# Sixteen attention heads without a loop, and the next head's q and k in slots 0, 1, 8 and 9

### What is the reference?

```python
q, k, v = x @ Wq, x @ Wk, x @ Wv                       # 16 heads of 64
logits = einsum('bhqd,bhkd->bhqk', q, k) + causal + pos_bias
probs = softmax(logits / dh)
attn = einsum('bhqk,bhkd->bhqd', probs, v) -> concat @ Wo + bo
x = x + layernorm(attention(layernorm(x)))
x = x + layernorm(moe(layernorm(x)))                   # shared expert + 8 experts, top 2 gated
```

### What does the change do?

All sixteen heads are written out on every engine. The projection of the next head's q and k moves to slots 0, 1, 8, 9 (that of head 0, batch 1, ahead of the slots), the later output projection of each batch by two slots, and the transposes of the inverse sums by one. The 32 bit copies of q and k have four places, in x_sb, and x is loaded a second time in the last head. The split of Wqk for a head is done at slot 10, two heads ahead.

```diff
-    WO = [12, 16]
+    WO = [12, 18]
-    TURN = [6, 10]
+    TURN = [7, 11]
-    QK = [2, 3]
+    QK = [0, 1]
...
-        iteration(0, 0, False)
-        with engine.Fori(1, PAIRS) as m:
-            iteration(m * 2 - 1, m, True)
-            iteration(m * 2, m, False)
-        iteration(H - 1, PAIRS, True)
+        for h in range(H):
+            iteration(h, (h + 1) // 2, h % 2 == 1)
...
-        qk_raw = [sb(f"qk_raw{i}", [P, W]) for i in range(NC)]
+        qk_raw = [[x_sb[:, (b * NC + k) * CH:(b * NC + k + 1) * CH, :].rearrange("p t d -> p (t d)") for k in range(NC)]
+                  for b in range(B)]
...
                 place_q(h, 1)
+                if last:
+                    for c in range(NCH):
+                        load_x(c)
...
-                if s == 0 and carried and not last:
-                    split_wqk(h + 1)
...
-                if s == 1 and not carried:
-                    pool.wait_ge(qk_psum, 2 * B)
-                    split_wqk(1)
+                if s == 10 and h + 2 < H:
+                    split_wqk(h + 2)
...
-                if not (isinstance(h, int) and h == 0 and b == 0):
-                    act.wait_ge(qk_lo, h * (2 * B) + 2 * b + half + 1 - NC)
-                act.activation(qk_raw[half][:], shared_ps[:], ACT.Copy).then_inc(qk_raw_ready, 1)
+                if h:
+                    act.wait_ge(qk_lo, (h - 1) * (2 * B) + 2 * b + half + 1)
+                act.activation(qk_raw[b][half], shared_ps[:], ACT.Copy).then_inc(qk_raw_ready, 1)
...
-                if s == S + LAG_DVE - 1:
-                    dve.wait_ge(acc_added, (PAIRS - 1) * B * NC + NC)
-                    moments(acc, 0, QB)
                 if s in WO_SLOT:
                     if s == max(WO_SLOT):
                         add_normed(0)
                     add_pair(PAIRS, *WO_SLOT[s])
+                    if WO_SLOT[s] == (0, NC - 1):
+                        dve.wait_ge(acc_added, (PAIRS - 1) * B * NC + NC)
+                        moments(acc, 0, QB)
```

More of the change, by code:

```diff
@@ L92, in transformer_block, with shared_uses, in_order @@
     QK_SLOT = {QB * b + QK[half]: (1, b, half) for b in range(B) for half in range(NC)}
-    FIRST_QK = {0: (0, 1, 0), 1: (0, 1, 1)}
     def qk_at(h, s, last):
-        first = FIRST_QK if isinstance(h, int) and h == 0 else {}
-        return [] if last else [(h + n, b, half) for n, b, half in ([first[s]] if s in first else [])
-                                + ([QK_SLOT[s]] if s in QK_SLOT else [])]
+        return [(h + QK_SLOT[s][0], *QK_SLOT[s][1:])] if s in QK_SLOT and not last else []
     TAIL = max(WO_SLOT) + 1
[L103 to L109, removed]
+    def shared_uses(h):
+        qk = [(s, "qk", h + n, b, half) for s, (n, b, half) in QK_SLOT.items() if h < H - 1]
+        wo = [(t % S, "wo", (h + 1) // 2 - 1, b, c) for t, (b, c) in WO_SLOT.items() if (t < S) == (h % 2 == 1) and h > 0]
+        assert len({u[0] for u in qk + wo}) == len(qk + wo)
+        return sorted(qk + wo)
     def half_of(odd):
         return slice(DH, P) if odd else slice(0, DH)
-    def in_order(engine, iteration):
-        iteration(0, 0, False)
-        with engine.Fori(1, PAIRS) as m:
-            iteration(m * 2 - 1, m, True)
-            iteration(m * 2, m, False)
-        iteration(H - 1, PAIRS, True)
+    def in_order(iteration):
+        for h in range(H):
+            iteration(h, (h + 1) // 2, h % 2 == 1)
     def own_and_carried(slots, s, h, odd=None):
@@ L225, in transformer_block, with turned @@
         banks = [score_ps[:, r * W:(r + 1) * W] for r in range(4)]
-        def turned(bank):
-            return trans_ps[bank][0:CH, P:2 * P]
+        def turned(bank, m):
+            return trans_ps[bank][0:CH, m * P:(m + 1) * P]
         moe_out = [shared_ps[:], out_ps[:], banks[0], banks[1]]
@@ L436, in _ @@
             load_v(0, 0)
-            in_order(sp, iteration)
+            in_order(iteration)
             load_inv(H - 1, 1, 0, PAIRS, True)
@@ L506, in split_wqk @@
             def split_wqk(h):
-                if not (isinstance(h, int) and h < 2):
+                if h:
                     pool.wait_ge(qk_psum, h * (2 * B))
@@ L553, in split_qk @@
                 pool.sem_inc(pool_passed, 1)
-                pool.tensor_copy(k_hl[b][:, 0, cols], qk_raw[half][:]).then_inc(qk_hi, 1)
+                pool.tensor_copy(k_hl[b][:, 0, cols], qk_raw[b][half]).then_inc(qk_hi, 1)
                 pool.wait_ge(qk_hi, n + 1)
                 pool.sem_inc(pool_passed, 1)
-                pool.tensor_tensor(k_hl[b][:, 1, cols], qk_raw[half][:], k_hl[b][:, 0, cols],
+                pool.tensor_tensor(k_hl[b][:, 1, cols], qk_raw[b][half], k_hl[b][:, 0, cols],
                                    ALU.subtract).then_inc(qk_lo, 1)
@@ L632, in _ @@
             take_bias(0, 0)
+            split_wqk(1)
             split_v(0, 0)
@@ L637, in iteration @@
                     slot(h, s, not (isinstance(h, int) and h == 0), isinstance(h, int) and h == H - 1, m, odd)
-            in_order(pool, iteration)
+            in_order(iteration)
             def split_wfc(e, i):
@@ L745, in _ @@
                 copy_v(t)
+            evacuate_qk(0, 1, 0)
+            evacuate_qk(0, 1, 1)
             def exp(h, s):
@@ L777, in split_hi @@
                             act.sem_inc(act_passed, 1)
-                            copy_inv(n, ib, ic, k % 2)
+                            copy_inv(n, ib, ic, k % 2, m)
                     act.activation(pT_hi[c][:, CH * g:CH * g + m, q * P:(q + 1) * P],
@@ L791, in copy_other, with copy_inv @@
                 act.activation(o_pair[b][c][half_of(odd), :], out_ps[half_of(not odd), :], ACT.Copy).then_inc(o_copied, 1)
-            def copy_inv(h, b, c, bank):
+            def copy_inv(h, b, c, bank, m):
                 if not (isinstance(h, int) and h == 0):
@@ L797, in copy_inv @@
                     act.sem_inc(act_passed, 1)
-                act.activation(inv_row[:, b * NC + c, :], turned(bank), ACT.Copy).then_inc(inv_evac, 1)
+                act.activation(inv_row[:, b * NC + c, :], turned(bank, m), ACT.Copy).then_inc(inv_evac, 1)
             def slot(h, s, carried, last, m, odd):
@@ L814, in iteration @@
                     slot(h, s, not (isinstance(h, int) and h == 0), isinstance(h, int) and h == H - 1, m, odd)
-            in_order(act, iteration)
+            in_order(iteration)
             def normalise_moe_in(b):
@@ L832, in _ @@
                     act.wait_ge(inv_psum, 1)
-                    copy_inv(H - 1, *TURN_SLOT[s], G_HEAD % 2)
+                    copy_inv(H - 1, *TURN_SLOT[s], G_HEAD % 2, 0)
             normalise_moe_in(0)
@@ L1021, in iteration @@
                     slot(h, s, not (isinstance(h, int) and h == 0), isinstance(h, int) and h == H - 1, m, odd)
-            in_order(dve, iteration)
+            in_order(iteration)
             def add_normed(b):
@@ L1029, in add_normed @@
                 inverse_std(1, lo, hi)
+                for c in range(NC):
+                    dve.wait_ge(x_loaded[NC * b + c], 32)
                 dve.tensor_tensor(shift[:, lo:hi], mv[:, lo:hi, 0], rstd[:, lo:hi], ALU.mult)
@@ L1245, in _, with wait_shared @@
             pe.wait_ge(nT_ready, NCH)
[L1248 to L1256, removed]
+            for half in range(NC):
+                pe.wait_ge(qk_raw_ready, NC + half)
+                project_qk(0, 1, half)
+            def wait_shared(h, s):
+                uses = [u for u in shared_uses(h) if u[0] < s] or (shared_uses(h - 1) if h else [])
+                if not uses:
+                    pe.wait_ge(qk_raw_ready, 2 * B)
                     return
-                else:
-                    _, kind, n, b, part = shared_uses(not odd)[-1]
-                    n = h - 1 + n
+                _, kind, n, b, part = uses[-1]
                 if kind == "qk":
@@ L1263, in wait_shared @@
                 else:
-                    pe.wait_ge(acc_added, (m - 1) * (B * NC) + b * NC + part + 1)
+                    pe.wait_ge(acc_added, n * (B * NC) + b * NC + part + 1)
             def scores(h, s):
@@ L1285, in scores, with turn_inv @@
                 last.then_inc(scores_ready, 1)
-            def turn_inv(h, b, c, bank):
+            def turn_inv(h, b, c, bank, m):
                 pe.wait_ge(inv_ready, h * (B * NC) + b * NC + c + 1)
                 t = QB * b + CH * c
-                return pe.transpose(turned(bank), row_inv[:, t:t + CH], ident[:])
+                return pe.transpose(turned(bank, m), row_inv[:, t:t + CH], ident[:])
             def transpose_probs(h, s, g, turns=()):
@@ L1302, in transpose_probs @@
                     for n, _, b, c in turns:
-                        turn_inv(n, b, c, k % 2)
+                        turn_inv(n, b, c, k % 2, min(CH, i + 1 - CH * g))
                 for j in range(CH * g, min(CH * (g + 1), i + 1)):
@@ L1349, in fillers @@
                 for _, _, b, c in own_and_carried(WO_SLOT, s, h, odd):
```

(8 more changed lines are left out.)

### What did one profiled run look like?

One profiled execution on the slowest core, in us unless ns is written; L12 is line 12 of the kernel. 1 busy time (PEld: TensorE's weight loads), 2 busy tenths in 40 slices (PEclk: granted clock), 3 DMA queues, 4 the chain that ended last, 5 costly groups with the idle time before them and its releaser, 6 DMA issues.

```text
span 949.6 us, 17627 instructions
## 1 busy us (share of the span) xinstructions
PE 792.6 (83%) x4244; PEld 642.2 (68%) x4244; DVE 697.1 (73%) x1564; ACT 635.7 (67%) x1404; POOL 415.4 (44%) x451
## 2 busy tenths in 40 slices
PE   3748799789899799989988979988647999999993
PEld 2636677667677677767766767777436787777772
DVE  5428587688678677858768856878667888898886
ACT  3338677677677777867767767787435776777763
POOL 2448654256236435535425623641332244444422
PEclk9979999999899999989999989999957999999997
DMA  7753334423343333333432334332200311111101
GB/s 253 267 165 73 79 76 104 90 61 81 87 94 78 88 79 84 73 83 74 104 84 62 83 84 94 78 80 54 56 22 1 114 68 66 67 66 66 45 1 44
DMA packets 61691, 79.01 MB, mean 83 GB/s; under 512 B 37312, under 2 KB 46656, under 8 KB 58304
## 3 DMA queue, kind: packets, MB, share of 16 engines
q1 hardware_dynamic: 61344, 77.84, 32.1%
q10 hardware_dynamic: 288, 0.59, 0.3%
HBM read 35.22 MB, written 9.63 MB: 47 GB/s over the span
## 4 chain that ended last, share of the span: by engine, by line
PE 49%; issue 16%; DVE 14%; ACT 9%; POOL 6%; DMA 2%; ACTq 1%; DVEq 1%; POOLq 0%; SPq 0%
PE out_ps L1325 9%; PE score_ps L1282 9%; PE trans_ps L1306 7%; DVE pT_lo L971 5%; ACT probs L754 4%; PE shared_ps L1339 3%; PE score_ps L1194 3%; PE trans_ps L1194 3%; PE score_ps L1196 3%; PE score_ps L1195 2%; DVE score_ps L958 2%; PE trans_ps L1195 2%; PE trans_ps L1196 2%; PE shared_ps L1194 2%; ACT pT_hi L779 2%
## 5 line engine op out<-in xcount | busy, mean ns | idle before, releaser
L958 DVE CUSTOM_DVE_ANT_0 score_ps<-score_ps,bias 128x128 f32<-128x128 f32 (+7 forms) x256 | 194.6, 760 | 112.1 <-PE score_ps L1282 74.5
L779 ACT ACTIVATE pT_hi<-trans_ps 128x512 fp32r<-128x512 f32 (+3 forms) x384 | 186.2, 485 | 94.7 <-PE trans_ps L1306 86.8
L1306 PE MATMUL trans_ps<-ident,probs 128*128 128x128 f32 x1152 | 196.3, 282 | 47.6 <-DVE pT_lo L971 46.2
L971 DVE TENSOR_TENSOR pT_lo<-trans_ps,pT_hi 128x512 fp32r<-128x512 f32 (+3 forms) x384 | 204.0, 554 | 42.9 <-ACT pT_hi L779 41.8
L754 ACT ACTIVATE probs<-score_ps,row_min 128x128 f32<-128x128 f32 (+7 forms) x256 | 189.4, 740 | 46.2 <-DVE row_min L958 42.7
L1282 PE MATMUL score_ps<-k_hl,q_hl 128*128 128x512 f32 (+2 forms) x768 | 193.2, 360 | 9.4 <-ACT probs L754 7.6
L1306 PEld LDWEIGHTS trans_ps<-ident,probs 128*128 128x128 f32 x1152 | 140.6, 144 | 84.0 <-DVE pT_lo L971 61.7
L1282 PEld LDWEIGHTS score_ps<-k_hl,q_hl 128*128 128x128 f32 x768 | 133.3, 192 | 33.8 <-ACT probs L754 15.2
L1325 PE MATMUL out_ps<-pT_hi,v_hl 128*128 128x512 f32 (+2 forms) x384 | 153.5, 403 | 1.1 <-DVE normed L993 1.1
L1081 DVE TENSOR_TENSOR pT_lo<-probs,pT_hi 128x512 fp32r<-128x512 f32 x144 | 132.9, 949 | 24.9 <-ACT pT_hi L846 15.0
L853 ACT ACTIVATE probs<-score_ps,layer_bias_T 128x512 f32<-128x512 f32 x144 | 97.9, 686 | 56.2 <-PE score_ps L1196 52.1
(11 more groups left out here) (128 smaller groups left out, 1295.9 us busy)
## 6 DMA issues: line engine op xcount, KB each, us to landing
q_hl<-k_hl SPq DMA_DIRECT2D x64, 256.0 KB, 3.4
k_hl<-k_hl SPq DMA_DIRECT2D x32, 512.0 KB, 4.3
v_scratch<-probs SPq DMA_DIRECT2D x16, 512.0 KB, 4.1
v_raw<-v_scratch SPq DMA_DIRECT2D x32, 256.0 KB, 4.0
inv_all<-inv_scratch SPq DMA_DIRECT2D x64, 128.0 KB, 3.3
bias_all<-gate_scratch SPq DMA_DIRECT2D x8, 1024.0 KB, 4.9
v_raw<-in_Wfc SPq DMA_DIRECT2D x8, 256.0 KB, 4.9
bias<-in_Wproj SPq DMA_DIRECT2D x8, 256.0 KB, 5.4
```

The costliest lines, as they stand in the source:

```text
L779: act.activation(pT_hi[c][:, CH * g:CH * g + m, q * P:(q + 1) * P], trans_ps[k % 2][:, 0:m * P].rearrange("p (m q) -> p m q", q=P), ACT.Co ...
L958: dve.tensor_tensor_reduce(out=ps, in0=ps, in1=bias_b[b][:, T - n:T], scale=1.0, scalar=3e38, op0=ALU.add, op1=ALU.min, accum_out=row_min[ ...
L971: dve.tensor_tensor(pT_lo[c][dst], trans_ps[k % 2][:, 0:m * P].rearrange("p (m q) -> p m q", q=P), pT_hi[c][dst], ALU.subtract).then_inc(p ...
L1306: last = pe.transpose(trans_ps[k % 2][:, o:o + P], probs[s % 4][:, j * P:(j + 1) * P], ident[:])
```

### How fast was the old version?

| what | value |
|---|---|
| median of 3 runs | 956.51 us (953.32 to 960.61) |
| the profiled execution's own time | 951.58 us |
| its span | 949.6 us |
| mean granted TensorE clock | 0.948 |
| busy PE / DVE / ACT / POOL | 792.6 / 697.1 / 635.7 / 415.4 us |
| chain of waits: PE / issue / DVE / ACT / POOL | 49% / 16% / 14% / 9% / 6% |

### What happened to the run time?

New time over old: 0.9672, so faster.

The changed kernel takes 925.68 us, median of 4 runs (924.71 to 928.18); the kernel before, beside it, 957.92 us (953.32 to 960.61). The ratio is 0.9672, 95% interval 0.9627 to 0.9717: 3.3% faster, inside the forecast range. The profiled execution took 928.18 us (span 926.4 us), the slowest of its four; the profiled one of before, 951.58 us, was among the fastest of its kernel. So the two spans differ by 23.2 us where the medians differ by 32.2 us.

The account below looks back on a forecast made before the run. TensorE was taken to set the pace, VectorE and ScalarE close behind, with VectorE standing at each jump back. 956.5 - 28 (jumps) - 10 (move of q and k) - 2 (head 1) + 2 (tail) gave about 919 us, range 907 to 933.

Parts of the forecast that it names:

- The jump back: At the loop's six jumps, VectorE stands with inputs ready; writing out removes 4.6 us each, 28 us in all.
- a crossing with and without a jump: PE from slot 15's scores to slot 2's: 10.9 us across the jump back, 6.9 us from head 14 to 15.
- The strongest way to the other side: Straight code's first fetch stalls every head crossing by 4.0 us or more: about 975 us; given little chance (slower 0.04).
- The move of q and k: Projections moved to slots 0, 1, 8, 9: 1.3 us net gain for each pair of heads, 10 us in all.
- gaps of 0.5 us in the slots 0, 1, 8 and 9: About 0.5 us of waiting for pT_lo in each of these slots, into which the moved projections partly fall.
- Head 1: No longer waits for the split of Wqk behind GpSimd's shaping of the biases: about 2 us gained.
- The tail: Loses about 2 us, since the moments and last inverse sums come one to two slots later.

### Why was the prediction right, and where its terms were off?

**The jump back was the gain, and it was VectorE's.** The kernel became 3.3% faster because VectorE no longer jumps back to the start of a loop body every two heads. The forecast took 28 us for six jumps of the loop, read from VectorE standing with its inputs ready and from a crossing with and without a jump. With VectorE alone written out the kernel took 924.17 us against 956.33 us, 32.2 us less; with everything but VectorE written out it took 958.73 us, nothing less. That is 5.4 us for each of six jumps in the medians. The traces give 4.7 us: with VectorE alone written out a pair of heads takes 72.6 us, and heads 2 to 14 together 472.3 us in place of 500.5 us. The forecast's 28 us agree with the trace that they were read from, but that was a run of 951.58 us, 5 us below its kernel's median, and by the medians the term was 4 us too small. Kernels in which VectorE jumps with two heads in an iteration scatter by 7 to 11 us between runs, the one with VectorE written out by 0.6 us (4 runs); that the length of the stalls is what varies fits this, but is not shown.

What VectorE waits for behind the jump is its code; the traces show this by two readings. The first is the time between an engine's branch and the next instruction of its queue. In the kernel before, the queues of TensorE, ScalarE, GpSimd and SyncE (which issues the DMAs) went on within about 0.3 us at each of the six jumps, VectorE's after 3.5 to 4.1 us. The branch at the jump (L117) and the first instruction behind it, 212 to 598 us (five jumps; nanoseconds of one, then start of the first and of the last):

```profile
L117 POOLq COMPARE_BRANCH  x5: 45/45/45, 245.9 to 554.2; - x5
L117 POOLq FUSED_REGOPS  x5: 50/50/50, 246.1 to 554.4; - x5
...
L117 ACTq COMPARE_BRANCH  x5: 45/45/45, 249.4 to 557.7; - x5
...
L117 ACTq FUSED_REGOPS  x5: 68/68/68, 249.6 to 557.9; - x5
L117 DVEq COMPARE_BRANCH  x5: 63/63/63, 249.7 to 558.0; - x5
L117 DVEq FUSED_REGOPS  x5: 85/85/85, 253.7 to 562.1; - x5
```

The second is the instruction packets that the DMA engines move, in the same stretch: first the kernel before, then the one with VectorE alone written out:

```profile
q14 instruction: 25, 0.20, 0.2%
```

```profile
q14 instruction: 7, 0.06, 0.0%
```

That is five packets of 8 KB in each iteration of the loop, at the same places of every iteration. At the jump from head 8 to head 9 one of them moved at 405.3 us, between the branch (403.5 us) and the next instruction (407.3 us), and another at 409.4 us, inside VectorE's second wait. With VectorE alone written out the whole stretch has seven packets, one about every 50 us and none where VectorE passes from an even to an odd head; the other four queues loop over the same bodies in both kernels, so hardly any of the 25 are theirs. VectorE had part of its two-head body brought in anew in each iteration. It also fits that the cost goes with the number of jumps (24.2 us gained where two jumps of six were left) and that registers in the waits don't bring it (72.6 us for a pair of heads with or without them). The Trainium skill, "Runtime: NRT & Kernel Launch", section "Instruction fetch mechanics", says that a taken branch to a page outside the current window forces a fetch before execution goes on, and that kernels prefer full unrolling for that. The traces agree in the stall of 3.7 us at VectorE's jump and in the packet inside it. The section gives TensorE a store four times that of most others; no run shows a size, but TensorE stood at no jump with two heads in an iteration and 3.1 us at one with four. ScalarE too went on 0.2 us behind its branch with two heads and 3.1 us behind it with four.

**The strongest way to the other side did not come.** The forecast named fetch stalls in straight code at every head, for about 975 us (fifteen stalls of 4.0 us on top of its 919 us are 979 us). The changed kernel has one wait of VectorE for "issue" of 1.1 us between 130 and 600 us, though it took in 32 large instruction packets (0.52 MB) in place of 12 (0.20 MB), beside 39 small ones in place of 47. So the packets of straight code came in without a stall that these rows show: 39 of them between 212 and 598 us, where the kernel before has 25.

**What the forecast did not have: straight code is slower between jumps.** Writing out the other engines as well cost 5.9 us (930.07 against 924.17 us), 0.85 us for each pair of heads (73.5 against 72.6 us). The forecast took the body of a head to be as fast in either form. For 3.5 to 3.8 us of it the cause is shown. In straight code a semaphore instruction ahead of the first transpose of a block takes the wait that ends last (for pT_lo, the low part of the block before, which VectorE writes), and the transpose follows 0.15 us behind pT_lo in place of 0.06. With one semaphore instruction added that takes the other wait, long fulfilled, so that the transpose awaits pT_lo itself, the kernel took 926.31 us. Two microseconds stay unexplained. Part of the cost lies ahead of the steady heads: with TensorE, ScalarE and GpSimd looping, head 2 began 135.2 to 135.5 us into the span, and with all of them written out 136.8 to 137.7 us; why is open.

**The move of q and k: nearly right by the pair, less than half in the sum.** The forecast was 1.3 us for each pair of heads and 10 us in all, as the projections would partly fall into gaps of 0.5 us in the slots 0, 1, 8 and 9. With the old slots put back a pair took 73.5 us, with the new ones 72.4 us: 1.1 us, with 2.3 us gained in an odd head and 1.2 us lost in an even one. One step of the forecast misread the gaps: an even head of the kernel before has them in slots 0 and 8 (0.49 and 0.50 us) and none in slots 1 and 9, where a projection can only add. The rest of the loss is the place given to the output projection; this is read from the slots, as no run moved it alone. In slots 2 and 10 of an even head it now waits for ScalarE to empty the shared bank of q and k, 1.05 us in the row below, and such a slot takes 2.6 us where it took 1.6. PE's timeline of the changed kernel, slots 1 and 2 of head 8:

```profile
360.12 0.40 PE L1194 MATMUL shared_ps<-nT_hi,wqk_hl 128*128 128x512 f32 x1
...
362.49 1.16 PE L1336 MATMUL shared_ps<-wo,o_pair 128*128 128x128 f32 x8 [1.05 <-ACT x_sb L712]
```

Over heads 2 to 14, of which seven are even, the slots made 5.4 us (477.8 us with all heads written out and nothing else, as with the old slots put back; 472.4 us in the changed kernel). Against the old slots put back the whole kernel gained only 2.0 us (927.72 against 925.68 us), as head 2 begins 1.6 us later and the last head and tail are 4.1 us longer. With VectorE alone written out and the old slots it took 924.17 us, so the new slots, the copies and the writing out of the other queues, taken together, bought nothing on top of that. VectorE alone written out together with the new slots was not run.

**Head 1 did not gain its 2 us.** The forecast was that q and k of head 2 would no longer wait for the split of Wqk behind GpSimd's shaping of the biases. That wait went, but GpSimd had as much to do as before and TensorE met it one step later, at the placed k. Counted from GpSimd's first split of v (58.08 us before, 61.21 us after) head 2 begins 77.3 us later before and 77.0 us later after. Waits from 40 to 130 us, of the kernel before and of the changed one:

```profile
PE shared_ps L1194 <- POOL wqk_hl L514: 15.2, 2, 11.2
```

```profile
PE score_ps L1279 <- DMA k_hl<-k_hl: 14.3, 3, 6.7
```

**The tail: right in size, by two parts that the forecast did not have.** The forecast was a loss of 2 us. From the start of head 15 to the end of the span it is 313.7 us before and 315.8 us after. But with the old slots put back it is 311.7 us: the new slots cost 4.1 us there, and the rest of the change gave 2.0 us back.

In sum, by the profiled runs: jumps -28.2, straight code in heads 2 to 14 +5.4, slots -5.4, start +2.8 (1.4 of it with the heads written out and nothing else), last head and tail +2.1, together -23.2 us (parts rounded), which is the difference of the spans. In the medians: the jumps gave 32.2 us where the forecast had 28, straight code took 5.9 us where it had none, and slots, start and tail together gave 4.4 us (930.07 to 925.68 us) where it had 10. -4.2 + 5.9 + 5.6 is 7.3 us, and the measured 925.7 us lies 7.2 us above the forecast's sum of 918.5 us. So two errors one way, 11.5 us together, were made good by 4.2 us the other way. That the forecast missed by 7 us and not by 11 is luck; that the kernel became clearly faster is not, as the jumps that the forecast named make the whole gain.

### What carries over to other kernels?

Where an engine stands with its inputs ready at the same instruction once in each iteration, time a crossing with the jump against one without it, and look whether instruction packets come at the same place of every iteration. Then write out that engine's loop first: here VectorE's alone gave the whole 32 us, and writing out the other four queues as well gave nothing and cost 6. Where an instruction on the chain needs two waits, let the instruction itself have the one that ends last, and put the one that is long fulfilled on an instruction ahead of it: here the other order cost about 0.09 us each time. When two uses of one bank swap places, look at who empties the bank in front of the one that moved.

### What was not expected of the hardware?

- A jump back cost VectorE 3.5 to 4.0 us at the first instruction behind it, often with a second wait of some 2 us a slot later (34.5 us in 12 pieces), while TensorE, ScalarE, GpSimd and the DMA queue jumped over bodies of the same two heads, went on within about 0.3 us, and lost nothing that the kernel's time shows (924.17 us). TensorE and ScalarE stood, for 3.1 us or more, only with four heads in the body.
- VectorE's loop of two heads brought in 25 instruction packets of 8 KB in five iterations; with VectorE written out the same stretch has 7.
- A matmul whose last wait, for VectorE, stood on a semaphore instruction of 51 ns ahead of it started 0.15 us behind VectorE's end, and one that held this wait itself 0.06 us (0.59 against 0.49 to 0.50 us of idle time at the same place). Handing the early wait to the semaphore instruction in place of the late one made the kernel 3.8 us faster by the medians, 3.5 us in heads 2 to 14 of the traces.
- Behind the stall at a jump, TensorE's first matmuls took 0.84 us where the same ones took 0.51 us without a jump ahead of them. The granted clock of that stretch in the kernel before, from 408 to 412 us (busy time of PE, weight loads, DVE, ACT and POOL, then the clock, the DMA share and GB/s), is the lower of its two levels, 1.2 in place of 2.4 GHz, after TensorE had stood 3.4 us. Over heads 2 to 14 the mean granted clock was 0.97 of full speed in the kernel before and 1.00 in the changed one, so part of what a jump cost was this slower stretch behind it:

```profile
408.00:412.00 4.00, 3.37 (x14) 2.95 (x14) 1.86 (x7) 1.97 (x5) 0.00 (x0) 0.50 0.41 84
```
